# A two-layer graph network on one core: the edge term added in PSUM, 3224 tiles, cut scans, and POOL waits per group

### Which function is being tuned?

```python
h = relu(layernorm(x))
m = relu(concat([h[src], edge_attr]) @ W_msg.T + b_msg)
m = relu(m @ W_msg2.T + b_msg2)
h_neigh = segment_sum(m, dst) / max(count(dst), 1)
x = x + concat([h, h_neigh]) @ W_apply.T + b_apply

h = relu(layernorm(x))
alpha = segment_softmax(edge_weight, dst)
agg = unit_norm(segment_sum(alpha * h[src], dst))
comb = unit_norm(0.5 * (h @ W_self + b_self + agg @ W_nb + b_nb))
x = x + layernorm(comb) * gamma + beta
```

### What was edited?

- **Tiles.** The edge list is padded to whole groups: 3224 tiles, 806 groups; 100 full passes and one of six groups.
- **Edge term in PSUM.** PE turns the gathered rows straight from `rows_ring` into `ps_m1t` and adds the edge product to it there, with `we_sb` as the stationary operand and 512 edges as the moving one. `z`, `z_sb` and DVE's addition are gone; every later stage is one group earlier, and DVE's sums two.
- **Waits.** POOL waits before each group for the turn (layer 1: the sums) of the group eight before. An index load waits for the gathers that used its half to have landed. An edge load waits for the turn of the group two before.
- **Scans.** The large DVE operations of the softmax steps are cut into parts, each linked by a semaphore to the next, apart from the subtraction and the last products. `carried_scan` gives its `n` a new value, the number of the carry, before it cuts the second scan.

```diff
-TILES_SB = 32
-T = -(-E // (P * TILES_SB)) * TILES_SB
+T = -(-E // (P * G)) * G
...
-NPOOL = T // TILES_SB
+NPOOL = -(-NG // 8)
+PARTS = 8
...
-            def load_idx(layer, half, h, free):
-                if free is not None:
-                    sp.wait_ge(free, 4 * half - 4)
+            def load_idx(layer, half, h, turn=None):
+                for k in range(4) if turn is not None else ():
+                    sp.wait_ge(s_rows[layer][4 * h + k], 64 * turn)
...
                         if later(chunk, 2):
-                            sp.wait_ge(S["z_in_psum"], 2 * chunk - 2)
+                            sp.wait_ge(S["m1t_in_psum"], 2 * chunk - 2)
...
             def gather(layer, table, i):
+                used = (S["m1t_in_psum"], S["sums1_in_psum"])[layer]
                 for h in range(2):
                     pool.wait_ge(s_idx[layer][h], 16 * i + 16)
-                    pool.sem_inc(S["pool_turns"], 1)
                     for k in range(4):
+                        if later(i):
+                            pool.wait_ge(used, 8 * i + 4 * h + k - 7)
+                        if k == 0 or later(i):
+                            pool.sem_inc(S["pool_turns"], 1)
+                        if not live(i, 4 * h + k, 0):
+                            break
...
-            def scan(dst, mask, data, op0, op1, initial, back):
+            def cuts(n):
+                return [(i * LEN // n, (i + 1) * LEN // n) for i in range(n)]
+
+            def scan(dst, mask, data, op0, op1, initial, back, n):
                 way = slice(None, None, -1) if back else slice(None)
-                link(dve.tensor_tensor_scan(dst[:, way], mask[:, way], data[:, way], initial, op0, op1))
+                for a, z in cuts(n)[way]:
+                    link(dve.tensor_tensor_scan(dst[:, a:z][:, way], mask[:, a:z][:, way], data[:, a:z][:, way], initial, op0, op1))
+                    initial = dst[:, a:a + 1] if back else dst[:, z - 1:z]
...
-                scan(dst, mask, data, op0, op1, initial, back)
+                scan(dst, mask, data, op0, op1, initial, back, n)
                 carries[0] += 1
                 n = carries[0]
...
-                scan(dst, mask, data, op0, op1, keep[:, 3:4], back)
+                scan(dst, mask, data, op0, op1, keep[:, 3:4], back, n)
...
             def less_max():
-                dve.tensor_tensor(wgt, wgt, tot, ALU.subtract).then_inc(S["less_max_ready"], 1)
+                for a, z in cuts(PARTS):
+                    dve.tensor_tensor(wgt[:, a:z], wgt[:, a:z], tot[:, a:z], ALU.subtract).then_inc(S["less_max_ready"], 1)
...
-                        dve.tensor_tensor(four(z_sb[slot]), four(ps_z[slot][:, :]),
-                                          rows_ring[:, G * k:G * k + G, :], ALU.add).then_inc(S["z_ready"], 1)
-                    sums_and_onehots(i, k, 4, 2, S["sums0_in_psum"], S["sums0_added"], S["onehot0_ready"])
+                    sums_and_onehots(i, k, 2, 0, S["sums0_in_psum"], S["sums0_added"], S["onehot0_ready"])
...
+                        pe.wait_ge(s_rows[0][k], 64 * i + 64)
+                        if later(g, 2):
+                            pe.wait_ge(S["m1t_ready"], g - 1)
+                        for j in range(G):
+                            pe.matmul(tiles(ps_m1t[slot])[j], rows_ring[:, G * k + j, :], ident[:, :], start=j == 0, stop=False, is_transpose=True)
                         pe.wait_ge(S2["edges_loaded"][c], 32 * i + 16 * (k // 4) + 16)
-                        if later(g, 2):
-                            pe.wait_ge(S["z_ready"], g - 1)
                         at = c * 1024 + slot * 512
-                        products(ps_z[slot][:, :], [(tiles(ef_ring[:, at:at + 512]), we_sb[:, :])]).then_inc(S["z_in_psum"], 1)
+                        pe.matmul(ps_m1t[slot][:, :], we_sb[:, :], ef_ring[:, at:at + 512], start=False, stop=True).then_inc(S["m1t_in_psum"], 1)
```

More of the change, by code:

```diff
@@ L142, in gnn @@
         wgt = work[:, 10 * 512:10 * 512 + LEN]
-        ef_ring, z_sb, m1t_sb, m2_sb = work[:, 0:2048], place[4:6], place[6:8], place[8:10]
+        ef_ring, m1t_sb, m2_sb = work[0:DE, 0:2048], place[6:8], place[8:10]
         ring4 = [rows_ring[:, 4 * n:4 * n + 4, :] for n in range(6)]
@@ L233, in bodies @@
                     between[stop]()
-            body(NBODY)
+            for i in range(NBODY, NPOOL + 1):
+                body(i)
         def live(i, k, lag):
@@ L321, in loads0 @@
                     if later(i):
[L322 removed]
+                        load_idx(0, half, h, i)
                     for c in range(2):
                         chunk = 2 * half + c
+                        if isinstance(i, int) and 2 * chunk >= NG:
+                            continue
                         if later(chunk, 2):
[L326 to L327 removed]
+                            sp.wait_ge(S["m1t_in_psum"], 2 * chunk - 2)
+                        sp.dma_start(ef_ring[:, c * 1024:(c + 1) * 1024],
                                      edge_t[ds(chunk, 1), :, :].rearrange("a p t -> (a p) t")).then_inc(S2["edges_loaded"][c], 16)
@@ L341, in _ @@
             for h in range(2):
-                load_idx(0, h, h, None)
+                load_idx(0, h, h)
             store_scalars(0)
             stage_scalars(0)
-            sp.wait_ge(S["ring_zeroed"], 1)
             loads0(0)
             at = 1
-            for stop, what in ((2, load_soft), (at_step[-1] + 1, lambda: store_scalars(1)), (at_step[-1] + 5, reload_x), (NPOOL, None)):
+            for stop, what in ((2, load_soft), (at_step[-1] + 1, lambda: store_scalars(1)), (at_step[-1] + 5, reload_x), (NBODY, lambda: loads0(NBODY))):
                 with sp.Fori(at, stop) as i:
@@ L351, in _ @@
                 at = stop
-                if what:
-                    what()
+                what()
             def load_ht(c, h, i):
@@ L389, in beside1 @@
                     for half in range(2):
-                        load_idx(1, 2 * c + half, half, S["sums1_in_psum"])
+                        load_idx(1, 2 * c + half, half, c)
             pairs(sp, beside1, lag=2)
@@ L454, in _ @@
                 pool.wait_ge(S2["ht_stored"][h], 16 * used(2, h))
-            each(pool, NPOOL, lambda i: gather(0, p_table, i))
+            each(pool, NBODY, lambda i: gather(0, p_table, i))
+            gather(0, p_table, NBODY)
             with pool.Fori(0, NBATCH) as c:
@@ L462, in _ @@
                 pool.wait_ge(S2["h2_stored"][h], 16 * used(4, h))
-            each(pool, NPOOL, lambda i: gather(1, h_table, i))
+            each(pool, NBODY, lambda i: gather(1, h_table, i))
+            gather(1, h_table, NBODY)
             with pool.Fori(0, NBATCH) as c:
@@ L828, in _ @@
                 layer1(i)
-            layer1(NBODY)
+            for i in range(NBODY, NPOOL + 1):
+                layer1(i)
             dve.wait_ge(S["norm_root_ready"], 1)
@@ L903, in products, with carry @@
                 return ins
-            def carry(n, back, groups):
-                if groups:
-                    pe.wait_ge(S["z_ready"], groups)
+            def carry(n, back):
                 pe.wait_ge(S["ends_ready"], n)
@@ L918, in _ @@
             pe.wait_ge(S["constants_made"], 6)
-            carry(1, 0, 0)
-            carry(2, 1, 0)
+            carry(1, 0)
+            carry(2, 1)
             pe.wait_ge(S["weights_loaded"], 48)
@@ L983, in _ @@
             for n, (step, back) in enumerate(((1, 0), (2, 1), (5, 0), (6, 1))):
-                between[at_step[step]] = lambda n=n, back=back, step=step: carry(3 + n, back, 8 * at_step[step])
+                between[at_step[step]] = lambda n=n, back=back: carry(3 + n, back)
             bodies(pe, layer0, between)
@@ L1022, in _ @@
                 layer1(i)
+            layer1(NBODY)
             def norms(c, h, i):
```

99 lines of the change are left out of this document (43 added, 56 removed).

### Where does the old version spend its time?

How to read it: one execution, slowest core, us unless ns; L and a number is a source line. 1 busy time by engine, 2 the same in 40 slices (tenths; PEclk the granted TensorE clock), 3 DMA queues, 4 the chain that set the end, 5 groups by cost and what they waited for, 6 DMA issues and landing times.

```text
span 8618.0 us, 124772 instructions
## 1 busy us (share of the span) xinstructions
PE 4989.1 (58%) x31459; PEld 4420.3 (51%) x31459; DVE 4066.7 (47%) x14617; ACT 1112.8 (13%) x1842; POOL 6262.0 (73%) x6528
## 2 busy tenths in 40 slices
PE   4777777777777777777744444444444444444444
PEld 3666666666666666666643333333333333333333
DVE  7555555555555555555553333333333333333336
ACT  2222222222222222222210000000000000000001
POOL 2777777777777777777657777777777777777772
PEclk9999999999999999999965555555555555555555
DMA  5332323233223333333332222222222222222222
GB/s 169 86 77 74 80 74 78 78 79 78 74 73 80 78 80 78 80 85 105 76 101 65 65 67 64 54 53 53 53 53 53 53 53 53 53 53 53 53 53 70
DMA packets 393788, 614.77 MB, mean 71 GB/s; under 512 B 171659, under 2 KB 249223, under 8 KB 392839
## 3 DMA queue, kind: packets, MB, share of 16 engines
q0 software_dynamic: 206848, 424.04, 19.2%
q1 hardware_dynamic: 186888, 190.15, 8.0%
HBM read 577.78 MB, written 35.92 MB: 71 GB/s over the span
## 4 chain that ended last, share of the span: by engine, by line
POOL 69%; issue 25%; PE 2%; DVE 2%; DMA 1%; DVEq 0%; SPq 0%; POOLq 0%; ACT 0%; ACTq 0%
POOL rows_ring L446 69%; PE bank L900 1%; PE bank L1028 0%; DVE acc L620 0%; DVE acc L609 0%; DMA rows_ring<-p_table,idx 0%; POOLq L191 0%; DVE stat L592 0%; SPq L338 0%; DVEq L609 0%; DVE acc L841 0%; DMA idx<-in_src_ring 0%; PE bank L891 0%; DVE work L874 0%; PE bank L897 0%
## 5 line engine op out<-in xcount | busy, mean ns | idle before, releaser
L446 POOL DMA_INDIRECT rows_ring<-p_table,idx x3232 | 3141.5, 972 | 1130.5 <-issue 1122.1
L446 POOL DMA_INDIRECT rows_ring<-h_table,idx x3232 | 3065.7, 949 | 1028.2 <-issue 984.3
L766 DVE TENSOR_TENSOR acc<-acc,bank 128x128 f32 x6464 | 1820.5, 282 | 2517.4 <-PE bank L900 2501.4
L900 PE MATMUL bank<-onehot,rows_ring 128*128 128x128 f32 x6464 | 1649.2, 435 | 2339.8 <-DMA rows_ring<-h_table,idx 2339.8
L900 PEld LDWEIGHTS bank<-onehot,rows_ring 128*128 128x128 f32 x6464 | 1417.4, 323 | 2571.6 <-issue 2242.3
L769 DVE TENSOR_SCALAR onehot<-iota,dloc,coef 128x128 f32<-128x128 f32 x6464 | 2286.3, 355 | 1.3 <-issue 1.2
L782 DVE TENSOR_TENSOR work<-bank,rows_ring 128x512 f32<-128x512 f32 x808 | 558.5, 691 | 1922.0 <-DMA rows_ring<-p_table,idx 1565.8
L900 PE MATMUL bank<-onehot,work 128*128 128x128 f32 x6464 | 935.1, 288 | 245.8 <-DVE onehot L769 239.2
L900 PEld LDWEIGHTS bank<-wmat,work 128*128 128x128 f32 x7264 | 983.4, 198 | 51.7 <-DVE acc L841 9.8
L900 PE MATMUL bank<-wmat,work 128*128 128x128 f32 x7264 | 987.7, 281 | 12.0 <-DVE acc L841 10.4
L900 PEld LDWEIGHTS bank<-onehot,work 128*128 128x128 f32 x6464 | 790.5, 193 | 387.4 <-DVE acc L766 348.3
(11 more groups left out here) (119 smaller groups left out, 782.9 us busy)
## 6 DMA issues: line engine op xcount, KB each, us to landing
work<-in_edge_t SPq DMA_DIRECT2D x404, 256.0 KB
rows_ring<-p_table,idx POOLq DMA_INDIRECT x3232
rows_ring<-h_table,idx POOLq DMA_INDIRECT x3232, 2.5
idx<-in_src_ring SPq DMA_DIRECT2D x404, 8.0 KB
ht_rows<-rows_ring SPq DMA_DIRECT2D x25, 256.0 KB, 2.1
p_table<-rows_ring SPq DMA_DIRECT2D x25, 256.0 KB, 2.2
work<-ht_rows SPq DMA_DIRECT2D x25, 256.0 KB, 2.6
h_table<-work SPq DMA_DIRECT2D x25, 256.0 KB, 2.3
```

Source lines behind the costliest of these rows:

```text
L446: pool.indirect_dma_start(out=rows_ring[:, 16 * h + G * k + j, :], out_offset=None, in_=table[:, :], in_offset=bass.IndirectOffsetOnAxis(a ...
L766: dve.tensor_tensor(win, win, ps_agg[k % 2][:, j * P:(j + 1) * P], ALU.add).then_inc(added, 1)
L900: ins = pe.matmul(tiles(dst)[t], left[t], right[t] if isinstance(right, list) else right, start=bias is None and n == 0, stop=n == len(pai ...
```

### How long did it take before?

| | us |
|---|---|
| median of three runs | 8606.74 (8605.71 to 8607.97) |
| span of the profiled execution | 8618.0 |
| POOL busy | 6262.0 (73%) |
| PE busy | 4989.1 (58%) |
| DVE busy | 4066.7 (47%) |
| ACT busy | 1112.8 (13%) |

### What was predicted before the run?

POOL's gather loop, its delays and stretches without gathers were taken as the bound. Terms -20.0, -7.7, -1.8, -36, +2.5 and +7 sum to -56: 8618.0 to about 8562 profiled, median forecast 8551 us, range 8528 to 8592.

### Did it help?

Run time went down by 0.8%.

The changed kernel takes **8538.28 us** (median of four runs, 8536.07 to 8539.41) against 8606.6 for the kernel before beside it: 68.3 us less, ratio **0.992** (0.9908 to 0.9932). The forecast was 8551 in a range of 8528 to 8592, faster with 0.79. The profiled execution took 8539.41 us.

A forecast was written before the change was run, and what follows sets the result against it.

The forecast's parts named there:

- Bound, tiles, padding, drain: POOL's gather loop sets the time; 16 gathers fewer -20.0 us, less padding -7.7, shorter drain after last landing -1.8.
- Scans in parts: Softmax steps: cutting long DVE operations lets held gathers in sooner, 31 us of holding in place of 67, -36 us.
- Rival 1: Softmax steps: short gaps between parts do not let gathers in, +15 in place of -36 us, 8602 us; chance 0.12.
- 1.25, in the middle of the next part but one: Scans' first passes: an admitted gather's successor reaches the same point 1.25 us later and waits 0.79 us for that part's end.
- Waits on POOL: POOL's new wait before each group of four gathers is met early and costs nothing; bounds 0 and 0.23 us each.
- Rival 3: POOL's 1,596 new waits cost time; at half of 0.23 us each 184 us, 8735 us, slower; chance 0.06.
- +2.5 at the start: SP's queue: the load for gathers 32 to 47 moves behind PE's fourth turn, +2.5 us (0 to 3.75).
- +7 at the reload: SP's queue at the reload of x: the edge load ahead waits for a later turn, +7 us (5 to 8.75).
- elsewhere the indices come over 10 us early and nothing moves: SP's queue: apart from the start and the reload of x, index loads have slack and add no time.
- rival 2: Backward softmax steps: late indices leave POOL idle 10 us in each of four steps, 8591 us; chance 0.08.
- hardly changes: PE's 3.75 us a group stays about the same after the edge product moves, beside POOL's 5.0 us.
- a clock well below 0.98: Sign of being wrong: a PE clock in layer 0 that far down, by which PE would become the bound.

The follow-up runs named there:

- the tiles alone: Kernel before with only the edge list padded to 3224 tiles (806 groups): 8597.95 us against 8621.79, ratio 0.9973.
- Seven and twelve parts: Changed kernel with every scan row, second scans too, cut in seven or in twelve parts: 8533.18 and 8541.49 us around 8537.44.
- the indices first: Changed kernel with SP loading the next half's indices ahead of the second edge load: 8524.46 us against 8621.79 for the kernel before, ratio 0.9886.

### Why was the prediction right, and which terms were not?

**The number.** The profiled execution was forecast at 8562 and has 8537.0; the median came within 13 us. That nearness is in part luck: the terms missed by -12.9 (long gathers), +6.6 (indices), -21.8 (gathers a little long) and +2.6 us (first gather), and some of the third lies between the two profiles and not in the change.

**Bound, tiles, padding, drain.** These stood as forecast: POOL's loop of 1.25 us sets the time in both layers, the two terms of the table agree to 0.2 us, and the tiles alone give the landings.

**Scans in parts: the mechanism right, the term too small.** Rival 1 is gone: a gap of 0.03 us between linked operations lets a gather in. Forecast were 31 us left, measured 18.3 (21.4 without the 3.1 at the start). The first passes of the four scans cost 3.7 us where 13.6 were worked out, the masking none of its 2.9, the limits 1.1 for 2.7; the second passes, whose parts are longer, 9.4 for 7.8. The step that failed is "1.25, in the middle of the next part but one": I let a gather be caught 0.19 us after its own start, whichever began first. Over nine profiles, the gathers beside a linked part of a scan fall into two clean kinds. Those that start up to 0.09 us after the part are not held; a part of 403 columns then takes 1.11 or 1.12 us in place of 1.06. From 0.11 on they are held and end 0.75 us after the part, unless they start in its last 0.2 us. So with parts of 403 columns the successor starts 0.75 + 0.305 = 1.055 us after a part's end, in the last 0.03 us of the next part, and goes free; so does the one after, 0.08 us into its part; the third, 0.18 in, is held (1177.30 above, with 1.63). The parts that the last two met, in the changed kernel:

```profile
1175.97 1.12 DVE L629 TENSOR_TENSOR_SCAN xq<-xq 128x403 f32<-128x403 bf16 x1
...
1177.12 1.06 DVE L629 TENSOR_TENSOR_SCAN xq<-xq 128x403 f32<-128x403 bf16 x1
```

Seven and twelve parts are this rule's test. It holds for parts behind a semaphore. An operation that follows another on DVE without one also held gathers that had begun 0.04 to 0.13 us before it: the masking of 1170.53 the gather of 1170.48, and, in the kernel before, the scan of 2151.98 the gather of 2151.87:

```profile
2151.87 7.75 POOL L446 DMA_INDIRECT rows_ring<-p_table,idx  x1 [0.30 <-issue]
...
2151.98 6.88 DVE L620 TENSOR_TENSOR_SCAN xq<-xq,work 128x3232 f32<-128x3232 bf16 x1
```

Why the two cases differ is not shown.

The Trainium skill (SBUF — State Buffer, section SBUF: two separate sides) says that the first to start holds the port pair for its whole instruction. These rows agree that one blocks the other. They differ in who comes first: a gather that starts up to 0.09 us second can go free and one that starts 0.1 us first can be held; the forecast read the earlier trace rows as agreeing, though the gather of 1170.48 is of the second kind. And a part that begins in the middle of a gather keeps its length.

The subtraction was rightly set apart in the forecast: its parts "have no wait between them", and the 3 us given to it became 3.4, as much as uncut. They did not move until the parts were linked.

**Waits on POOL: nothing, as forecast.** Rival 3 is refuted by the kernel without them.

**SP's queue: the two places right, two more overlooked.** +2.5 at the start became 3.58 - 0.53 = +3.05; +7 at the reload became 14.42 - 8.08 = +6.3. The step that failed is "elsewhere the indices come over 10 us early and nothing moves": after two of the backward steps POOL waited 4.0 and 2.8 us (1.4 and 3.0 in the second profile of the changed kernel). That is rival 2 in small, where it had 10 us in each of four. What was added has one cause, the index load standing behind an edge load that now waits for a turn; the 7.8 us that the reload had cost before are its own.

**Little delays: not in the sum.** Layer 0 lost 14 us of gathers that were tens of ns too long. That this came with the edge term and the moved stages, not with tiles, cuts or POOL's waits, is shown by the runs that have these alone or lack them (17.8, 2.5 and 6.6 us). How is argued only: in the kernel before, the gathers beside one-hots of DVE alone (696 of them) were 20 ns too long each, those with a window's addition beside them too (858) 4 ns, so what counts seems to be which short DVE operation runs when a gather begins, and taking the addition of 691 ns out of DVE's order moved that: in the changed kernel only 98 gathers stand beside one-hots alone. No kernel with the edge term alone was run.

**PE: not the bound, but no longer at 3.75 us a group.** I wrote that this "hardly changes", and named a clock well below 0.98 as a sign of being wrong. Windows of the changed kernel, columns as in the earlier trace rows:

```profile
1000.00:2000.00 1000.00, 825.25 (x4539) 590.14 (x4539) 412.16 (x1608) 239.25 (x397) 755.35 (x790) 0.90 0.29 78
...
1104.00:1106.00 2.00, 2.00 (x5) 0.56 (x3) 0.00 (x0) 0.00 (x0) 1.70 (x2) 0.50 0.24 66
1106.00:1108.00 2.00, 2.00 (x8) 1.52 (x8) 0.00 (x0) 0.60 (x1) 1.39 (x3) 0.50 0.11 33
```

The clock is 0.90, yet PE needs 825 us where POOL's loop needs 1000, and POOL waits for it only by way of SP's edge loads and the indices behind them.

### What carries over to other kernels?

When a long DVE operation holds gathers, the gap matters more than the length: leave a real gap, by a semaphore between the pieces, and try pieces for which piece plus gap is about the period of the gather loop (here 1.21 and 1.25 us). A wait that is free on the engine that has it can still cost on the queue that feeds it: for each load in an ordered queue ask what stands ahead of it and what that now waits for. And cost a moved stage also by the small things it stops doing on the engine that it leaves.

### What was not expected of the hardware?

TensorE's granted clock fell when the edge product moved behind the turn. PE in the changed kernel:

```profile
1100.40 1.06 PE L907 MATMUL bank<-onehot,work 128*128 128x128 f32 x8
1103.45 1.01 PE L966 MATMUL bank<-ident,rows_ring 128*128 128x128 f32 x4 [1.99 <-DMA rows_ring<-p_table,idx]
1104.39 2.07 PE L969 MATMUL bank<-work,we_sb 64*128 64x512 f32 x2
...
1106.80 1.92 PE L907 MATMUL bank<-wmat,work 128*128 128x128 f32 x8
...
1112.14 1.05 PE L907 MATMUL bank<-wmat,work 128*128 128x128 f32 x8
```

With the edge product right behind the turn, all of a group's work waits for its rows, and PE stands still for up to 2 us at once. After this wait the granted clock is 0.50 (the level of 1.2 GHz) from 1104 to 1110, and the same eight matmuls take 1.92 us, not 1.05. Before, the product stood apart, PE's waits in that stretch were below 1 us, and the window had 0.99. In the kernel with four narrow products, waits of 1.8 to 2.1 us between 1127 and 1149 were followed by matmuls at full speed, so such a wait does not always bring the clock down; what decides is left open. By itself it cost no time: with the indices first the clock is 0.91 too, and no gather waits longer than 0.3 us. Whether it lengthened the waits for indices in the changed kernel is not shown.
